# Attention stacks built by SBUF-to-SBUF transfers instead of selection matmuls, with a folded row maximum

### What does this kernel compute?

```python
h = layer_norm(x, ln1_w, ln1_b)
q = (h @ Wq + bq).reshape(B, L, N_HEADS, HEAD_DIM)
k = (h @ Wk + bk).reshape(B, L, N_HEADS, HEAD_DIM)
band = (j > i) | (i - j > WINDOW)
scores = jnp.einsum('blhd,bmhd->bhlm', q, k) * scale + bias   # bias is the lowest float where band
attn = jax.nn.softmax(scores, axis=-1)
ctx = jnp.einsum('bhlm,bmhd->blhd', attn, v).reshape(B, L, D)
x = x + ctx @ Wo + bo
```

### What was edited?

The selection matmuls, their matrices and their evictions are gone. The high and low parts of queries and keys are kept for all heads, queries twice (one copy with the even heads zeroed, one with the odd), and DMAs copy 32 rows at a time into the stacks: three for the queries of a pair (128 KB each, issued by the sync engine) and three for its keys (64 KB each, issued by ScalarE after the first half's remainders and after the first GELU). The query bias is added by one more matmul in each half. The stacks now hold 96 rows and two rows of maxima. The mask is not added any more: as a row's keys of the earlier block and of its own block are complementary but for one column, a predicated copy folds the two blocks into one, and a reduction takes the maximum. The value projection is split around the context's transposes, the order of scores is shifted by one head, the first scores come after the second projection, and the layer's output is written over its own input tile `x2`.

```diff
 
 
-MAX_AT = 6
-SCORES_AT = ((0, 0), (0, 1), (0, 2), (0, 3), (1, 0))
-STATS_AT = 5
+MAX_AT = 5
+SCORES_AT = ((0, 0), (0, 1), (0, 2), (0, 3))
+STATS_AT = 9
+NO_KEYS = (0, 1)
 DOWN_AT = (0, 0, 1, 2, 2, 4, 6, 7)
-ACT_K = (4,)
 
 SLOTS = 4
 RUN = 4
...
+            def stack(b, p):
+
+                g, rows = p // 4, slice(BLOCK * (p % 4), BLOCK * (p % 4) + BLOCK)
+                until(sp, qkl_done, b, 3 * g + 2)
+                for c in range(3):
+                    at_rows = slice(BLOCK * c, BLOCK * c + BLOCK)
+                    q_part = (q_h, q_l)[Q_STACK[c] == "lo"]
+                    sp.dma_start(q_pad[at_rows, p, :, :].bitcast(F32), q_part[rows, g, :, :].bitcast(F32))\
+                        .then_inc(q_stacked[p], 16)
+
+            def attention(b, ahead, stored=None):
+                for p in range(NPAIR):
+                    if p == 2 and stored is not None:
+                        finish(stored)
+                    if p == 6 and ahead:
+
+                        until(sp, x_used, b, 1)
+                        sp.dma_start(x_in[:, :, :], x_rows[b + 1]).then_inc(x_loaded, 16)
+                    stack(b, p)
+                if stored is not None:
+                    zero_slots(b - 1)
...
+                    for part in range(2):
+                        row = MAX_ROW + part
+                        sp.dma_start(q_pad[row:row + 1, 4 * half:4 * half + 4, :, :].bitcast(F32),
+                                     maxT[8 * part:8 * part + 8, :]).then_inc(max_rows[half], 16)
...
+                sp.sem_inc(x2_free, 1)
...
             def qk_hi(b, g):
-                for i in range(2):
-
-                    until(act, qk_ready, b, 2 * g + i + 1)
-                    nc.scalar.activation(qk_h[:, i, :], ffn_bank[i][:, :], ACT.Identity,
-                                         bias=qkv_bias[:, 2 * i + g:2 * i + g + 1]).then_inc(qkh_done, 1)
-
...
+                until(act, qk_ready, b, 2 * g + 1)
+                for par in range(2):
+
+                    nc.scalar.activation(q_h[:, g, par, :], ffn_bank[0][:, :], ACT.Copy,
+                                         scale=parity[:, par:par + 1]).then_inc(qkh_done, 1)
+                until(act, qk_ready, b, 2 * g + 2)
+                nc.scalar.activation(k_h[:, g, :], ffn_bank[1][:, :], ACT.Identity,
+                                     bias=qkv_bias[:, 2 + g:3 + g]).then_inc(qkh_done, 1)
+
+            def values(b, u):
+                until(act, v_ready, b, u + 1)
+                dst = v_ones[:, 2 * u:2 * u + 2, 0:NH * VW].rearrange("p t (h w) -> p t h w", w=VW)[:, :, :, 1:VW]
+                nc.scalar.activation(dst, ffn_bank[u][:, :].rearrange("p (t h d) -> p t h d", t=2, d=HD),
+                                     ACT.Copy).then_inc(v_done, 1)
+
+            def stack_k(b, g):
+                until(act, qkl_done, b, 3 * g + 3)
+                for p in range(4 * g, 4 * g + 4):
+                    rows = slice(BLOCK * (p % 4), BLOCK * (p % 4) + BLOCK)
+                    for c in range(3):
+                        k_part = (k_h, k_l)[K_STACK[c] == "lo"]
+                        act.dma_start(k_stack[BLOCK * c:BLOCK * c + BLOCK, p, :].bitcast(F32),
+                                      k_part[rows, g, :].bitcast(F32)).then_inc(k_stacked[p], 16)
...
                 if b is not None:
                     qk_hi(b, 0)
-                    values(b)
+                    values(b, 0)
                 if c is not None:
                     round_banks(c, cT_ready, mix_bank, cn_h, cTh_done)
                 if b is None:
                     weights_out()
                 if b is not None:
-                    stacks_out(b, range(0, 4))
+                    stack_k(b, 0)
+                    values(b, 1)
                     qk_hi(b, 1)
                 if c is not None:
                     round_banks(c, n2T_ready, mix_bank, cn_h, n2Th_done)
-                if b is not None:
-                    stacks_out(b, range(4, NPAIR))
                 for m in range(NM):
+                    if b is not None and m == 1:
+                        stack_k(b, 1)
                     if c is not None:
                         gelu(c, m)
                     if b is not None and m == MAX_AT:
...
-            def qk_lo(b, g, i):
-                until(dve, qkh_done, b, 2 * g + i + 1)
-                nc.vector.scalar_tensor_tensor(qk_l[:, i, :], ffn_bank[i][:, :],
-                                               qkv_bias[:, 2 * i + g:2 * i + g + 1],
-                                               qk_h[:, i, :].bitcast(F32), ALU.add, ALU.subtract)\
+            def qk_lo(b, g):
+                until(dve, qkh_done, b, 3 * g + 2)
+                for par in range(2):
+                    nc.vector.scalar_tensor_tensor(q_l[:, g, par, :], ffn_bank[0][:, :], parity[:, par:par + 1],
+                                                   q_h[:, g, par, :].bitcast(F32), ALU.mult, ALU.subtract)\
+                        .then_inc(qkl_done, 1)
+                until(dve, qkh_done, b, 3 * g + 3)
+                nc.vector.scalar_tensor_tensor(k_l[:, g, :], ffn_bank[1][:, :], qkv_bias[:, 2 + g:3 + g],
+                                               k_h[:, g, :].bitcast(F32), ALU.add, ALU.subtract)\
                     .then_inc(qkl_done, 1)
...
 
+                dve.wait_ge(x2_free, LEAD + c)
...
             def head_max(b, h):
                 until(dve, s_ready, b, h + 1)
                 apart(dve, "DVE")
-                for t in range(NT):
-                    bank = score_bank[2 * (h % 2) + t // 2]
-                    c0 = 2 * P * (t % 2)
-                    lo = P if t == 0 else 0
-                    block_ = bank[:, c0 + lo:c0 + 2 * P]
-                    last = nc.vector.tensor_tensor_reduce(
-                        out=block_, in0=block_, in1=mask[:, lo:2 * P],
-                        scale=1.0, scalar=LOWEST, op0=ALU.add, op1=ALU.max, accum_out=row_max[:, t, h:h + 1])
+                if h in NO_KEYS:
+
+                    nc.vector.memset(score_bank[2 * (h % 2)][:, 0:P], MASKED).then_inc(no_keys, 1)
+                    until(dve, no_keys, b, NO_KEYS.index(h) + 1)
+                    apart(dve, "DVE")
+                for u in range(2):
+                    keys = score_bank[2 * (h % 2) + u][:, :].rearrange("p (t k) -> p t k", t=2)
+
+                    nc.vector.copy_predicated(keys[:, :, 0:P - 1],
+                                              wraps[:, 0:P - 1].unsqueeze(1).broadcast_to([P, 2, P - 1]),
+                                              keys[:, :, P + 1:2 * P]).then_inc(merged, 1)
+                for u in range(2):
+                    keys = score_bank[2 * (h % 2) + u][:, :].rearrange("p (t k) -> p t k", t=2)
+                    until(dve, merged, b, 2 * h + u + 1)
+                    last = nc.vector.tensor_reduce(row_max[:, 2 * u:2 * u + 2, h], keys[:, :, 0:P + 1], AX_X, ALU.max)
                 last.then_inc(max_done, 1)
...
                 until(dve, down_ready, c, u + 1)
-                nc.vector.tensor_tensor(y[:, 2 * u:2 * u + 2, :].rearrange("p t d -> p (t d)"),
+                nc.vector.tensor_tensor(x2[:, 2 * u:2 * u + 2, :].rearrange("p t d -> p (t d)"),
                                         ffn_bank[u][:, :],
                                         x2[:, 2 * u:2 * u + 2, :].rearrange("p t d -> p (t d)"), ALU.add)\
...
             def iteration(b, c, ahead):
                 if b is not None:
-                    qk_lo(b, 0, 0)
-                    qk_lo(b, 0, 1)
+                    qk_lo(b, 0)
                 if c is not None:
                     normalise(c)
                 if c is not None:
                     rest_of_banks(c, mix_bank, cn_h, cTh_done, cn_l, cTl_done)
-                if b is not None:
-                    k_stack_of(b, 0)
-                    k_stack_of(b, 1)
                 if c is not None:
                     after_attention(c, 0)
-                if b is not None:
-                    k_stack_of(b, 2)
-                if c is not None:
                     after_attention(c, 1)
                     aggregate2(c)
-                if b is not None:
-                    k_stack_of(b, 3)
-                else:
+                if b is None:
                     bias_rows()
                 if b is not None:
-                    head_max(b, 0)
-                    qk_lo(b, 1, 0)
-                    qk_lo(b, 1, 1)
-                    head_max(b, 1)
-                    head_max(b, 2)
-                for k in range(KD):
-                    if b is not None:
-                        k_stack_of(b, 4 + k)
-                    if c is not None:
-                        rest_of_bank(c, k, mix_bank, cn_h, n2Th_done, cn_l, n2Tl_done)
+                    qk_lo(b, 1)
+                    for h in range(3):
+                        head_max(b, h)
+                if c is not None:
+                    rest_of_banks(c, mix_bank, cn_h, n2Th_done, cn_l, n2Tl_done)
                 if b is not None:
```

(182 more changed lines are left out.)

44 lines of the change are left out of this document (8 added, 36 removed).

### What did one profiled run look like?

The page is one execution under the profiler, slowest core; times in us unless marked ns, Lnnn a source line. Parts: engine busy times, 40 slices in busy tenths (PEclk is TensorE's granted clock), DMA queues, the critical chain, the costliest instruction groups (busy, mean ns, idle before and its releaser), DMA issues.

```text
span 2719.0 us, 54976 instructions
## 1 busy us (share of the span) xinstructions
PE 2571.6 (95%) x16704; PEld 2042.6 (75%) x16705; DVE 1648.6 (61%) x6722; ACT 1419.0 (52%) x2584; POOL 1346.7 (50%) x1812
## 2 busy tenths in 40 slices
PE   4899999999999999999999999999999999995998
PEld 4577777777877777777777777777777778774776
DVE  4566666556566666665566666666665565652564
ACT  0455555555555555555555555555555555542654
POOL 2344455554455544455454455444555544551576
PEclk9899999999999999999999999999999999997999
DMA  3000110000110110000001100010100010102553
GB/s 90 14 10 25 25 24 25 24 25 17 25 23 18 18 23 25 24 25 24 24 17 24 25 20 19 19 25 25 24 25 24 25 17 25 24 12 82 178 186 111
DMA packets 75831, 95.93 MB, mean 35 GB/s; under 512 B 10515, under 2 KB 66195, under 8 KB 75667
## 3 DMA queue, kind: packets, MB, share of 16 engines
q1 hardware_dynamic: 63124, 61.95, 9.8%
q0 software_dynamic: 12672, 33.58, 3.4%
HBM read 59.84 MB, written 52.43 MB: 41 GB/s over the span
## 4 chain that ended last, share of the span: by engine, by line
PE 71%; DVE 14%; issue 7%; POOL 3%; DMA 2%; ACT 2%; SPq 1%; POOLq 0%; DVEq 0%; ACTq 0%
PE ffn_bank L1175 18%; PE ffn_bank L1330 16%; PE score_bank L1347 8%; PE score_bank L1289 7%; DVE score_bank L964 6%; PE mix_bank L1363 6%; PE score_bank L1175 4%; DVE row_max L964 2%; PE score_bank L1197 2%; POOL probs L575 2%; DVE k_stack L953 1%; PE score_bank L1268 1%; PE score_bank L1269 1%; PE ffn_bank L1268 1%; PE ffn_bank L1269 1%
## 5 line engine op out<-in xcount | busy, mean ns | idle before, releaser
L575 POOL TENSOR_SCALAR_AFFINE_SELECT probs<-probs 128x768 f32<-128x768 f32 (+1 forms) x768 | 517.1, 711 | 536.4 <-ACT probs L689 536.4
L964 DVE CUSTOM_DVE_ANT_0 score_bank<-score_bank,mask 128x256 f32<-128x256 f32 (+1 forms) x2048 | 724.4, 424 | 78.4 <-PE score_bank L1289 78.0
L689 ACT ACTIVATE probs<-score_bank 128x512 f32<-128x512 f32 (+1 forms) x1024 | 463.9, 568 | 378.1 <-PE score_bank L1347 378.1
L1330 PE MATMUL ffn_bank<-w,hidden 128*128 128x256 f32 x2048 | 497.9, 379 | 0.8 <-ACT hidden L672 0.8
L1330 PEld LDWEIGHTS ffn_bank<-w,hidden 128*128 128x128 f32 x2048 | 363.5, 190 | 41.4 <-ACT hidden L672 1.2
L995 DVE COPY ctxT<-mix_bank 128x512 f32<-128x512 f32 x128 | 88.5, 691 | 458.5 <-PE mix_bank L1363 458.5
L1289 PEld LDWEIGHTS score_bank<-k_stack,q_pad 128*128 128x128 f32 x2048 | 294.2, 192 | 91.9 <-DVE row_max L964 65.2
L1289 PE MATMUL score_bank<-k_stack,q_pad 128*128 128x256 f32 (+1 forms) x2048 | 341.6, 292 | 18.5 <-DVE row_max L964 16.5
L1347 PE MATMUL score_bank<-q_pad,k_stack 128*128 128x512 f32 (+1 forms) x1024 | 302.3, 416 | 0.8 <-DVE row_max L964 0.4
L672 ACT ACTIVATE hidden<-ffn_bank,b_col 128x512 f32<-128x512 f32 x256 | 176.2, 688 | 238.1 <-PE ffn_bank L1175 237.7
L964 DVE DVE_READ_ACCUMULATOR2_ANT row_max<- 128x1 f32 x2048 | 282.0, 138 | 0.0
(11 more groups left out here) (208 smaller groups left out, 4760.2 us busy)
## 6 DMA issues: line engine op xcount, KB each, us to landing
attended<-shape_constants SPq DMA_DIRECT2D x32, 544.0 KB, 10.1
x_in<-in_L_attn_x SPq DMA_DIRECT2D x32, 512.0 KB, 3.5
hidden<-attended SPq DMA_DIRECT2D x18, 512.0 KB, 4.0
q_pad<-maxT SPq DMA_DIRECT2D x256, 8.0 KB
ctxT<-attended SPq DMA_DIRECT2D x8, 512.0 KB, 4.3
attended<-y,y_rows POOLq DMA_INDIRECT x128, 2.4
x_in<-attended SPq DMA_DIRECT2D x4, 512.0 KB, 4.0
probs<-attended SPq DMA_DIRECT2D x4, 512.0 KB, 4.2
```

Source lines behind the costliest of these rows:

```text
L575: done = nc.gpsimd.affine_select(out=part, in_=part, compare_op=ALU.is_ge, fill=0.0, base=0 if sign == 1 else WINDOW - P, pattern=[[0, n], ...
L689: nc.scalar.activation(probs[:, p % 4, 4 * P * kc:4 * P * kc + n], score_bank[kc][:, 0:n], ACT.Exp, scale=SCALE).then_inc(exp_done, 1)
L964: last = nc.vector.tensor_tensor_reduce(out=block_, in0=block_, in1=mask[:, lo:2 * P], scale=1.0, scalar=LOWEST, op0=ALU.add, op1=ALU.max, ...
L1330: last = mm(ffn_bank[t // 2][:, D * (t % 2):D * (t % 2) + D], hidden[:, m, P * t:P * t + P], w2[:, m, :], start=m == 0, stop=m == NM - 1)
```

### What were the times without the change?

| | |
|---|---|
| time, median of 3 (range) | 2723.55 us (2721.64 to 2724.47) |
| profiled execution, its own time | 2720.79 us |
| its span | 2719.0 us |
| TensorE busy | 2571.6 us, 95% |
| VectorE busy | 1648.6 us, 61% |
| ScalarE busy | 1419.0 us, 52% |
| GpSimd busy | 1346.7 us, 50% |
| DMA moved | 95.93 MB, mean 35 GB/s |
| chain of work that ended last, by engine | PE 71%, DVE 14%, issue 7% |

### Did it help?

Change in run time: +10.0%.

The changed kernel takes 2996.51 us (median of 4 runs, 2994.06 to 3001.32) against 2723.11 us before: ratio 1.1004, 95% interval 1.0986 to 1.1021. It is 273 us slower.

What follows compares the result with a forecast made beforehand. TensorE was taken to set the time, at 74.45 us a batch, 32 times. Removal gave 7.4 us per batch; new waits and losses left 2.1 us, 67 us in all: 2655 us, range 2560 to 2765.

Steps and rivals of the forecast that it cites:

- What was removed: On TensorE's path: four selection matmuls per pair, 0.94 us, give back 7.5 us per batch; two added bias matmuls cost 0.5 us.
- Waits turned up by the removal: On TensorE: most of the 7.4 us gained per batch should turn into waits, because the selections covered VectorE's work.
- 0.9 us before the output projection: Half of the value projection now covers the context's normalisation, leaving an estimated 0.9 us of wait.
- 3 us before the third head's scores: After the second query/key projection, copies and remainders precede the first maximum; TensorE has two heads to score: about 3 us.
- 0.6 us before the feed-forward: The feed-forward input waits behind three maxima: about 0.6 us.
- 0.8 us where scores alternate with the down projection: Perhaps 0.8 us lost where scores alternate with the down projection, ScalarE's issues included.
- The maximum by predicated copies and reductions: Folded maximum per head: two predicated copies and two reductions, 1.5 us against 1.35 us before, so no gain.
- The strongest way to the other side: Copies and reductions cost 2.2 us a head, VectorE paces scores, 4 us per batch more lost: 2790 us; slower overall 0.23.
- The transfers: 4.7 MB per batch at about 150 GB/s: an estimated 31 us, mostly hidden behind 72 us of work.
- the price of ScalarE's issues: ScalarE's DMA issues had no term of their own; they were included in the 0.8 us lost beside the down projection.
- The predicted sum: Whole kernel: 2.1 us gained per batch, 67 us in all, giving 2655 us; chances faster 0.70, same 0.07, slower 0.23.
- 0.4 of waits for evictions: TensorE's waits for the evictions of the selection matmuls go too, some 0.4 us per batch.

### Why was the prediction wrong?

The main cause of the measured outcome is that ScalarE issues 24 key transfers per batch itself, in two runs of 12, each in front of an operation that TensorE needs soon. An issue takes ScalarE about 0.61 us, so it is held for 7.4 us ahead of the second value eviction and 8.4 us ahead of the second GELU, and TensorE waits 81.0 and 156.5 us in all. With the 24 issues moved to the sync engine and the same bytes moved, the kernel took 2668.0 us instead of 2996.5 us, which is 1.9% faster than before the change (ratio 0.9809, interval 0.9792 to 0.9825).

Point by point:

- What was removed. The selection matmuls, put at 7.5 us a batch on TensorE's path, did go, for 0.5 us of bias matmuls. No run tests this term alone. With ScalarE's issues gone, TensorE's busy time was 181.3 us below that of the kernel before (2571.6 to 2390.3), which is 5.7 us a batch and not 7.0.
- Waits turned up by the removal, put at 0.9 us before the output projection, 3 us before the third head's scores, 0.6 us before the feed-forward and 0.8 us where scores alternate with the down projection. With ScalarE's issues gone, one batch shows 0.47, 2.88, 1.02 and 0.78 us: 5.15 us against 5.3, and the waits of these kinds average 5.4 us a batch over the run. The waits are where the prediction put them; that their sum is so close is partly luck, as 0.47 stands for 0.9 and 1.02 for 0.6. Behind the longest of them matmuls run at half clock, for a stretch that varies: two successive batches with nearly the same waits (5.5 and 5.4 us) and the same 460 matmuls took 72.0 and 74.5 us, at a granted clock of 0.98 and 0.93.
- The maximum by predicated copies and reductions, put at 1.5 us a head and "no gain": 1.33 us against 1.35 (and 0.31 us more for each of the first two heads), so there was no gain, and 1.5 was a little high. The strongest way to the other side that the prediction named, 2.2 us a head with VectorE pacing the scores, did not happen; the slowdown came another way.
- The transfers, put at 150 GB/s and mostly hidden. They do hide: TensorE never waits for a stack in the changed kernel, and cutting each key transfer to a sixteenth gave 43.5 us in the one run of it.
- The step that failed is the price of ScalarE's issues. The prediction folded them into the 0.8 us a batch for scores and down projection, as if they were almost free. They take 24 x 0.614 = 14.7 us of ScalarE's time a batch and cost 328.5 us in all (2996.5 - 2668.0), which is 10.3 us a batch. Some 247 us of it is the second group, which stands between the first two of eight GELUs: moved away alone, the kernel took 2749.9 us. ScalarE's share of busy time before, 52%, gave no sign of it, since it tells nothing of where in the program the 12 issues would stand.
- The clock was left out altogether. It was 1.00 through the batches before (from 100 to 2400 us). In the changed kernel it fell to 0.50 around the waits, and the same 15748 matmuls were busy 121.8 us longer than with all keys issued by the sync engine (2512.1 against 2390.3 us).

The predicted sum, 2.1 us gained per batch and 2655 us, is near what the kernel does without ScalarE's issues (1.76 us per batch, 74.45 to 72.69; 2668.0 us). Part of that is luck, as two misses nearly cancel. TensorE's busy time fell by 5.7 us a batch, where 7.0 were forecast (7.5 less 0.5); the matmuls at half clock fit this miss, but no run prices them apart. Its idle time grew by 3.9 us a batch (147.4 to 272.7 us in all), where 4.9 were forecast (5.3 less 0.4 of waits for evictions); waits for maxima that were there before, 23.3 us or 0.7 a batch, were not taken off in the sum. For the kernel as it was changed the forecast was wrong by 341.5 us.

The Trainium skill, page "DMA: Bandwidth & Descriptors", section "Issuing engines are not separate DMA queues", says that issuing from several engines saves only the sequencer's time for starting a transfer, which it calls usually small beside the transfer. Here 0.61 us on ScalarE stands beside a median of 3.7 us from issue to landing, so for one transfer the trace roughly agrees. Twelve in a row held ScalarE for 7.4 and 8.4 us, and TensorE behind it; there the time was not small, and the measurement decides.

### What carries over to other kernels?

A DMA issue is an instruction in its engine's program: count the issues in a row, multiply by the issue time that the trace shows, and look for what stands behind them in that program, not for the engine's share of busy time. An engine with nothing else to do can take them: the sync engine, with 48 issues of about 0.6 us in a batch of 72.7 us, left TensorE 3.6 us of waits for a stack in the whole run. When TensorE has been busy without a gap, price a wait that it will newly meet above its length, as the matmuls behind it may run at half clock: here 156.5 us of waits went together with 98.8 us of longer matmul time.

### What did the runs show of the hardware?

- The time of an issue did not follow the bytes: 0.61 us for 32 rows of 2 KB or of 128 bytes on ScalarE, 0.59 us for 32 rows of 2 KB or of 4 KB on the sync engine; the input load of 512 KB into 128 partitions was issued in 0.40 us.
- In the second group some issues took up to 2.2 us, with 4 KB transfers too (2.13 us). In one batch such an issue took 2.09 us from 1330.48 us on, when the sync engine's last issue before it, a 544 KB store, had ended at 1329.52 us. So the two engines were not issuing at the same time there; the reason was not tried.
- The same key transfers landed in a median of 3.7 us when ScalarE issued them and 2.0 us when the sync engine did, in one queue with the queries. The reason was not tried.
